# Node logits with keys spread by TensorE and small row transfers, and a finishing stage that begins with tile 0's heads

## The edit

Node logits: the key row is spread by a matmul with a row of ones into PSUM, where VectorE reads it, in place of GpSimd's `partition_broadcast`. The gathers of source and destination rows are done two units of four at a time, in four places instead of two; the table stores are cut in halves along the same dimension and put in rounds 8 to 11, those of destination rows behind the last load of x. VectorE's five pieces of row work and TensorE's turn of the index come one round later. The slot of the last tile isn't cleared before its load of 106 rows, and that load waits only for the slot.

Finishing stage: the first two tiles of `xp` are loaded right after `W_out`; the small loads for the bias and the parameter rows go to ScalarE's queue, with semaphores of their own. VectorE forms the sums and the constants before it copies the turned weights, and splits the bias into its three bf16 parts between the heads of tile 0 and those of tile 1. The bias matmul of each tile is the last of its projection, not the first.

```diff
...
 gf = carve(2 * NG, 1).rearrange("p (k g) -> p k g", k=2)
-key, lt = carve(NG, P), carve(NC * NG, CP).rearrange("p (q g) -> p q g", q=NC)
+ones1 = carve(P, 1)
+lt = carve(NC * NG, CP).rearrange("p (q g) -> p q g", q=NC)
 ui, uf, gu, tu, ti, gc = (carve(NC, CP, dt) for dt in (I32, F32, F32, F32, I32, I32))
...
             if is_last(n, j):
-                sp.wait_ge(x_zero, 1)
+                sp.wait_ge(xl_ready[j], n)
                 sp.dma_start(xin[0:LAST, j], a["x"][(NT - 1) * P:N, :]).then_inc(x_in[j], 16)
...
 
-        def store_source_rows():
-            sp.wait_ge(rows_b, 2)
-            sp.dma_start(lob_d.rearrange("(q p) e -> p q e", p=CP), loRb).then_inc(rows_out, 16)
-            sp.dma_start(hib_d.rearrange("(q p) e -> p q e", p=CP), hiRb).then_inc(rows_out, 16)
-
-        def store_destination_rows():
-            sp.wait_ge(rows_b, 3)
-            sp.dma_start(dlb_d.rearrange("(q p) e -> p q e", p=CP), dlRb).then_inc(rows_out, 16)
+        def store_rows(table, rows, part, made):
+            sp.wait_ge(rows_b, made)
+            units = table[part * CP:(part + 2) * CP, :].rearrange("(q p) e -> p q e", p=CP)
+            sp.dma_start(units, rows[:, part:part + 2]).then_inc(rows_out, 16)
         pipeline(sp, S, NT, [(0, load), (0, plan)],
-                 [(4, (), store_tiles), (5, (), load_tiles), (7, (), store_source_rows), (9, (), store_destination_rows)])
+                 [(4, (), store_tiles), (5, (), load_tiles), (8, (), lambda: store_rows(lob_d, loRb, 0, 2)),
+                  (9, (), lambda: store_rows(lob_d, loRb, 2, 2)), (10, (), lambda: store_rows(hib_d, hiRb, 0, 2)),
+                  (11, (), lambda: store_rows(hib_d, hiRb, 2, 2))])
+        store_rows(dlb_d, dlRb, 0, 3)
+        store_rows(dlb_d, dlRb, 2, 3)
         sp.wait_ge(for_store, 1)
...
         sp.wait_ge(tile_in, 32)
-        sp.wait_ge(rows_out, 48)
+        sp.wait_ge(rows_out, 96)
         sp.wait_ge(stored, 16)
...
         def stats(n, j):
-            if is_last(n, j):
-                dve.wait_ge(xl_ready[j], n)
-                nc.vector.memset(xin[:, j], 0.0).then_inc(x_zero, 1)
             dve.wait_ge(x_in[j], n * 16 + 16)
...
                 for q in range(NC):
-                    nc.vector.tensor_scalar(lt[:, q], key[0:CP], uf[:, q:q + 1], None, ALU.is_lt).then_inc(keys, 1)
+                    nc.vector.tensor_scalar(lt[:, q], psB[0:CP, 0:NG], uf[:, q:q + 1], None, ALU.is_lt).then_inc(keys, 1)
                 dve.wait_ge(keys, 5 + NC)
...
         pipeline(dve, S, NT, [(0, stats), (1, normalise), (0, fold), (0, plan)],
-                 [(5, (), source_rows), (6, (), source_index), (7, (), destination_rows), (8, (), edge_index), (9, (), groups)])
+                 [(6, (), source_rows), (7, (), source_index), (8, (), destination_rows), (9, (), edge_index), (10, (), groups)])
         dve.wait_ge(logits_turned, 1)
...
         nc.gpsimd.iota(gi, [[1, NG]], base=0, channel_multiplier=0).then_inc(iotas, 1)
+        nc.gpsimd.memset(ones1, 1.0).then_inc(iotas, 1)
         nc.gpsimd.iota(ui, [[CP, NC]], base=0, channel_multiplier=1).then_inc(iotas, 1)
...
 
-        def plan(n, j):
-            step = step_of(n, j)
-            if step == 6:
-                pool.wait_ge(keys, 5)
-                nc.gpsimd.partition_broadcast(key, key1, P).then_inc(key_b, 1)
-
-        def source_rows():
+        def source_rows(part):
             pool.wait_ge(edges_in, 64)
             pool.wait_ge(gidx, 2)
-            for q in range(NC):
+            for q in range(part, part + 2):
                 pool.indirect_dma_start(srcRi[:, q], None, src_d, bass.IndirectOffsetOnAxis(ap=gc[:, q:q + 1], axis=0)
...
 
-        def destination_rows():
-            for q in range(NC):
+        def destination_rows(part):
+            for q in range(part, part + 2):
                 pool.indirect_dma_start(dstRi[:, q], None, dst_d, bass.IndirectOffsetOnAxis(ap=gc[:, q:q + 1], axis=0)
                                         ).then_inc(dst_rows_in, 16)
-        pipeline(pool, S, NT, [(0, deviation), (0, plan)], [(3, (), source_rows), (4, (), destination_rows)])
+        pipeline(pool, S, NT, [(0, deviation)], [(3 + k, (), piece) for k, piece in enumerate((lambda: source_rows(0), lambda: source_rows(2),
+                                                                               lambda: destination_rows(0), lambda: destination_rows(2)))])
 
...
 
+        def spread_key(n, j):
+            if isinstance(n, int) and n * S + j == 5:
+                pe.wait_ge(iotas, 3)
+                pe.wait_ge(keys, 5)
+                nc.tensor.matmul(psB[:, 0:NG], ones1, key1, start=True, stop=True).then_inc(key_b, 1)
+
         def turn_index():
...
                 last.then_inc(turned, 1)
-        pipeline(pe, S, NT, [(0, turn), (1, sum_logits)], [(7, (), turn_index)])
+        pipeline(pe, S, NT, [(0, turn), (1, sum_logits), (0, spread_key)], [(8, (), turn_index)])
         for g in range(2):
             pe.wait_ge(kept[g], sum(t // 2 % 2 == g for t in range(0, NT, 2)))
+        pe.wait_ge(keys, 5 + NC)
         for t in range(NT):
...
         sp.dma_start(wo, a["W_out"].rearrange("(k p) i -> p k i", p=P)).then_inc(w_in, 16)
-        for name, to in row.items():
-            sp.dma_start(to[:], a[name].partition_broadcast(P)).then_inc(w_in, 16)
-        sp.dma_start(bhT[:], a["bias_h"].rearrange("h o -> o h")).then_inc(w_in, 16)
-        sp.dma_start(brow[:], a["b_out"].rearrange("(a o) -> a o", a=1)).then_inc(w_in, 16)
-        sp.dma_start(bs1[:], a["bs1"].partition_broadcast(P)).then_inc(w_in, 16)
+        for t in range(2):
+            sp.dma_start(xp[:, t].rearrange("p h o -> p (h o)"), xp_d[t * P:(t + 1) * P, :]).then_inc(xp_in[t], 16)
         for b, bank in enumerate(("sp", "fq")):
...
         def load(t):
+            if t < 2:
+                return
             if t >= R:
...
         nc.vector.memset(ones3[:], 1.0).then_inc(b_ready, 1)
-        dve.wait_ge(w_in, 16 * LOADS)
-        for k in range(KD):
-            dve.wait_ge(wT_turned, k + 1)
-            nc.vector.tensor_copy(woT[:, k], psT[:, k % 2]).then_inc(wT_ready, 1)
-
         nc.vector.tensor_scalar(rsum[:], acc[:, :, HD + 8:HD + 9].to_broadcast([P, NT, H]), -1.0, 1.0, ALU.mult, ALU.add).then_inc(sums_ready, 1)
...
         dve.wait_ge(sums_ready, 3 + H)
-
-        dve.wait_ge(b_summed, 1)
-        nc.vector.tensor_tensor(brow[:], psX[0:1, 0], brow[:], ALU.add).then_inc(b_split, 1)
-        for i in range(3):
-            dve.wait_ge(b_split, 2 * i + 1)
-            nc.vector.tensor_copy(bpart[:, i], brow[:]).then_inc(b_split, 1)
-            dve.wait_ge(b_split, 2 * i + 2)
-            if i < 2:
-                nc.vector.tensor_tensor(brow[:], brow[:], bpart[:, i], ALU.subtract).then_inc(b_split, 1)
 
...
             link(nc.vector.memset(first_row[:, b:b + 1], float(NE * NT * P - 1 + b * REGION * P)))
-        dve.wait_ge(br_in, 32)
+        for k in range(KD):
+            dve.wait_ge(wT_turned, k + 1)
+            nc.vector.tensor_copy(woT[:, k], psT[:, k % 2]).then_inc(wT_ready, 1)
+
+        def split_bias(t):
+            if t:
+                return
+            dve.wait_ge(bias_in, 32)
+            dve.wait_ge(b_summed, 1)
+            nc.vector.tensor_tensor(brow[:], psX[0:1, 0], brow[:], ALU.add).then_inc(b_split, 1)
+            for i in range(3):
+                dve.wait_ge(b_split, 2 * i + 1)
+                nc.vector.tensor_copy(bpart[:, i], brow[:]).then_inc(b_split, 1)
+                dve.wait_ge(b_split, 2 * i + 2)
+                if i < 2:
+                    nc.vector.tensor_tensor(brow[:], brow[:], bpart[:, i], ALU.subtract).then_inc(b_split, 1)
+            dve.wait_ge(rows_in, 64)
+            dve.wait_ge(br_in, 32)
 
...
             dve.wait_ge(idx_ready, k + 1)
-        steps([(5, bias_up), (3, stats_out), (0, heads), (2, add_beta), (3, residual), (6, choose), (6 + SH, add_shared), (7, place)])
+        steps([(5, bias_up), (3, stats_out), (0, heads), (0, split_bias), (2, add_beta), (3, residual), (6, choose), (6 + SH, add_shared), (7, place)])
 
...
     def _(pe):
-        pe.wait_ge(w_in, 16 * LOADS)
+        pe.wait_ge(w_in, 16)
         for k in range(KD):
...
         pe.wait_ge(wT_ready, KD)
+        pe.wait_ge(bias_in, 32)
         for k in range(KD):
...
         pe.wait_ge(b_ready, 1)
-        pe.wait_ge(b_in, 16)
-        pe.wait_ge(ws_in, 64)
 
...
                 pe.wait_ge(y_centred, t - 1)
-            nc.tensor.matmul(psY[:, t % 2], ones3[:], bparts[:], start=True, stop=False)
             for k in range(KD):
-                last = nc.tensor.matmul(psY[:, t % 2], rT[:, t % 2, k * P:(k + 1) * P], woT[:, k], start=False, stop=(k == KD - 1))
-            last.then_inc(y_summed, 1)
+                nc.tensor.matmul(psY[:, t % 2], rT[:, t % 2, k * P:(k + 1) * P], woT[:, k], start=(k == 0), stop=False)
+            if t == 0:
+                pe.wait_ge(b_in, 16)
```

(23 more changed lines are left out.)

## The computation

```python
def gnn(x, edge_index, Wh, att_src, att_dst, bias_h, W_out, b_out, gamma, beta):   # x is the layer norm of the input
    xp = jnp.einsum('ni,hio->hno', x, Wh)
    a_src = jnp.einsum('hno,ho->hn', xp, att_src)
    a_dst = jnp.einsum('hno,ho->hn', xp, att_dst)
    e = leaky_relu(a_src[:, src] + a_dst[:, dst])          # src, dst: edges and one self loop per node
    alpha = segment_softmax(e, dst)
    out_h = segment_sum(alpha * xp[:, src], dst) + bias_h
    y = transpose(out_h).reshape(N, 512) @ W_out.T + b_out
    return layernorm(y) * gamma + beta

x = x + gnn(layernorm(x), ...)
x2 = layernorm(x)
x = x + gelu(x2 @ Ws1 + bs1) @ Ws2 + bs2 + bank_sp(x2) + bank_fq(x2)   # each bank: top-1 of 8 experts, capacity 5120
```

## The kernel as it stood

| | |
|---|---|
| median time | 2809.24 us |
| profiled execution, its own time | 2810.09 us |
| its span | 2808.4 us |
| TensorE, VectorE, ScalarE, GpSimd busy | 85%, 68%, 47%, 58% of the span |
| node logits, first deviation to `as_d` store | 7.97 to 172.55 us |
| GpSimd's `partition_broadcast` | 0.70 us, from 41.06 us, after 6.19 us idle; the next GpSimd instruction comes at 48.89 us |
| VectorE waits for loads of x in this stage | 36.5 us, 13 times |
| finishing stage: first load, `W_out` turned from | 1809.97 us, 1818.30 us |
| TensorE's granted clock, 1820 to 1845 us and 1845 to 2340 us | 0.69 and 0.94 of full speed |

### Its profile

The page is one execution under the profiler, slowest core; times in us unless marked ns, Lnnn a source line. Parts: engine busy times, 40 slices in busy tenths (PEclk is TensorE's granted clock), DMA queues, the critical chain, the costliest instruction groups (busy, mean ns, idle before and its releaser), DMA issues. The chain is left out here.

```text
span 2808.4 us, 64498 instructions
## 1 busy us (share of the span) xinstructions
PE 2398.5 (85%) x16637; PEld 1907.0 (68%) x16638; DVE 1901.7 (68%) x4504; ACT 1311.7 (47%) x3078; POOL 1633.7 (58%) x1729
## 2 busy tenths in 40 slices
PE   4669898798798888888888888789999985999998
PEld 2458898343698788888878888645555543777776
DVE  5659898924897877877777777667777863333332
ACT  1247776012465555555555555344444332444444
POOL 3347777211577777777777777512434444666665
PEclk8889999899799999999999999989999997999999
DMA  5768786374577777777777777634546424975775
GB/s 151 216 202 257 246 253 192 101 151 123 157 201 202 203 203 202 203 203 199 200 201 201 201 205 202 197 117 128 151 127 153 129 68 126 207 152 112 129 134 97
DMA packets 297199, 484.49 MB, mean 173 GB/s; under 512 B 132367, under 2 KB 146879, under 8 KB 297074
## 3 DMA queue, kind: packets, MB, share of 16 engines
q0 software_dynamic: 107280, 287.55, 40.6%
q1 hardware_dynamic: 164128, 154.49, 19.9%
q10 hardware_dynamic: 25686, 41.17, 4.0%
HBM read 404.31 MB, written 83.31 MB: 174 GB/s over the span
## 5 line engine op out<-in xcount | busy, mean ns | idle before, releaser
L951 POOL DMA_INDIRECT g<-xp_d,ix x832 | 829.0, 996 | 263.7 <-issue 207.9
L1050 PE MATMUL psO<-g,wh 128*128 x5568 | 717.0, 280 | 0.0
L1050 PEld LDWEIGHTS psO<-g,wh 128*128 128x128 f32 x5568 | 680.9, 197 | 0.0
L1046 PE MATMUL psO<-first,onehot 128*128 128x137 f32 x1856 | 322.3, 297 | 160.8 <-ACT first L1025 154.4
L1025 ACT ACTIVATE first<-g,first 128x128 f32 x928 | 319.2, 391 | 282.8 <-SPq L932 278.7
L1021 ACT ACTIVATE wh<-onehot,first 128x128 f32<-128x128 f32 x928 | 316.8, 388 | 216.7 <-DVE onehot L982 121.7
L1046 PEld LDWEIGHTS psO<-first,onehot 128*128 128x128 f32 x1856 | 256.9, 196 | 195.7 <-ACT first L1025 187.1
L985 DVE TENSOR_TENSOR wh<-onehot,first 128x512 f32<-128x512 f32 x464 | 321.6, 693 | 48.6 <-DVE onehot L982 0.5
L1002 DVE TENSOR_TENSOR acc<-acc,psO 128x265 f32 x464 | 197.6, 426 | 172.0 <-PE psO L1050 156.2
L647 PE MATMUL psV<-t,loT 128*128 128x196 bf16 x2088 | 247.0, 250 | 35.3 <-issue 23.8
L582 POOL DMA_INDIRECT gs<-as_d,ixC x232 | 224.0, 966 | 74.3 <-issue 70.1
(11 more groups left out here) (279 smaller groups left out, 3546.1 us busy)
## 6 DMA issues: line engine op xcount, KB each, us to landing
x10E<-dlb_d SPq DMA_DIRECT2D x58, 512.0 KB
lob<-lob_d SPq DMA_DIRECT2D x58, 384.0 KB
hib<-hib_d SPq DMA_DIRECT2D x58, 384.0 KB
g<-xp_d,ix POOLq DMA_INDIRECT x832
xT_d<-xT ACTq DMA_DIRECT2D x49, 256.0 KB, 3.6
x10E<-xT_d POOLq DMA_DIRECT2D x49, 256.0 KB
xp_d<-x10E ACTq DMA_DIRECT2D x49, 256.0 KB
xpF<-xp_d SPq DMA_DIRECT2D x49, 256.0 KB
```

Of the source, the lines that this page charges most:

```text
L951: pool.indirect_dma_start(g[:, s, k].rearrange("p h o -> p (h o)"), None, xp_d, bass.IndirectOffsetOnAxis(ap=ix[:, s, k:k + 1], axis=0)).t ...
L1046: nc.tensor.matmul(psO[:, s % 4, 0, 0:HD + 9], onehot[:, w, k], first[:, w, k], start=(k == 0), stop=(k == UT - 1))
L1050: last = nc.tensor.matmul(psO[:, s % 4, bank, at:at + HD], wh[:, w, k, h - 1], g[:, bass.ds(slot_of, 1), k, h].rearrange("p a o -> p (a o) ...
```

## On the chip

New time over old: 0.989, so faster.

The changed kernel takes 2778.47 us (median of 4 runs, 2772.3 to 2783.52) against 2808.62 us for the kernel before in the same sessions (4 runs): a ratio of 0.989, 95% interval 0.9875 to 0.9906, or about 30 us less. The forecast was 2784 us, between 2769 and 2797.

What follows compares the result with a forecast made beforehand. Interruptions of VectorE were taken to set the end of node logits, and late sums and heads to delay the finishing stage's first projection. 8 + 15 - 4 = 19 us plus 6 gave 25 us, 2809 to 2784 us, range 2769 to 2797.

Steps and rivals of the forecast that it cites:

- The key: Node logits: a matmul replaces GpSimd's key broadcast, ending VectorE's waits of 5.47 and 2.76 us; about 8 us less.
- The stores in small pieces: Node logits: stores in quarters, one per round, keep 3 us of the 8.26 us wait for loads of x.
- The gathers in pieces: Node logits: spread row gathers keep 3 us of the 6.08 us wait for x; 8 us gained together with the stores.
- The last load: Node logits, last tile: its load, no longer issued after the clearing, can start four tiles earlier; 7 us of 8.08 saved.
- The 4 us given back to a busy DMA: Node logits: DMA engines already 0.72 busy at 217 GB/s must pass the same bytes in less time; 4 us lost.
- The finishing stage: Start of the finishing stage: sums and constants during the weight load, tile 0's heads before the bias split; about 6 us less.

## Afterwards

### Why the prediction was right, and which of its terms were not

The main cause of the 30 us is that node logits no longer stops its tiles: this stage ends 18.6 us earlier (172.55 to 153.92 us). Two parts make it. With the key spread by TensorE alone the kernel took 2798.74 us against 2805.39, and with gathers and stores in pieces alone 2795.27 us. On VectorE, the engine that sets the pace of the stage, the waits for loads of x fell from 36.5 to 26.0 us, and those for the key and the deviation behind it from 8.2 to 0.7 us. The second cause is the finishing stage: with its part of the change alone the kernel took 2794.19 us. Time, sign and size were forecast (2784 us; measured 2778.47), but some terms missed, and their errors partly cancel.

- The key, forecast at 8 us: right. VectorE, which compares the key, waited 5.47 us for GpSimd's broadcast and 2.76 us for a deviation behind it. With the key alone changed the first wait is 0.74 us, the second gone, tile 9 comes 6.5 us earlier and the last tile 9.4, and the stage ends 8.1 to 10.5 us earlier. The comparison reads from PSUM in 2.33 us where it took 1.48 us from SBUF. The broadcast itself was 0.70 us of work; GpSimd stood idle for 6.19 us before it and for 7.1 us after it, with no instruction to show for it. The Trainium skill (GPSIMD Engine Reference, Instruction dispatch) says that the first call to a freshly loaded kernel pays a load of its code of about 6 us that shows as no instruction; the 6.19 us in front of the broadcast agree with it.
- The stores in small pieces, forecast to leave 3 us of a wait of 8.26 us, a gain of 5: too low. The whole wait went, and with it one of 2.88 us at tile 36. Of 13.6 us of waits for loads between tile 20 and tile 47, 3.7 us are left. With the pieces alone tile 36 came 11.0 us earlier and the last tile 9.0 us. The load of tile 28 was issued behind 464 KB of stores in SyncE's queue and landed 12.1 us later. That run also had VectorE's row work one round later, so the share of the pieces by themselves isn't shown.
- The gathers in pieces, forecast to save 3 us of a wait of 6.08 us at tile 16: wrong. The wait became 7.87 us, and 7.85 us with the pieces alone. What stood ahead of that tile's load was the store of the 464 tile numbers, 4 bytes each: with it moved one round on and the first gathers left in place, tile 16 didn't wait, but tiles 15, 19 and 20 did, and the sum over tiles 15 to 20 stayed 8.1 us. In that run the DMA engines moved 296 GB/s with gathers and no such store in flight, and 109 GB/s in the 5 us behind the store's packets, which points to the store; how store and gathers share in the waits is open. The gathers' own hold on GpSimd, 3.87 us on VectorE before, became 1.78 and 0.66 us.
- The last load, forecast to save 7 us since it can start four tiles earlier: this is the step that failed. Its wait fell only from 8.08 to 6.80 us, and with this part alone the kernel took 2806.36 us against 2805.39. It started 4.3 us earlier beside tile 47, under three tiles of 1.6 us and not four, since its slot is free only then; and it took 10.5 us from issue to use where it had taken 8.05. That is 1.8 us won. An earlier start hides little of a load that is slow by its shape: while the load of 106 rows was alone in flight, 0.12 to 0.13 of 16 DMA engines were busy, two of them, and from issue to use it took 8 to 10.5 us. Cut into 96 and 10 rows, the wait is gone, the logits are stored 10.5 us earlier, and the kernel takes 0.9863 of the time of before and not 0.989 (intervals of 0.9841 to 0.9884 and 0.9875 to 0.9906). The Trainium skill (DMA: Bandwidth & Descriptors, Why a DMA increments its semaphore by 16 and not by 1) says that a DMA runs on the largest number of engines, at most 16, that divides the slowest dimension of both sides. For 106 rows that gives two engines, and the share in the trace agrees; for 96 rows 16 engines.
- The 4 us given back to a busy DMA: not seen as a loss of its own. The 0.72 and 217 GB/s that the prediction took for the stage are those of 30 us in it (110 to 140 us); over the stage the share was 0.59 and rose to 0.66, the rate rose from 173 to 194 GB/s, and with the key alone changed the 6.5 us won at tile 9 were 8.0 us at tile 28. The 1.8 us more before tile 16 and the 2.5 us more of the last load may be such a loss; no run tells. That the stage came out at 18.6 us where 19 us were forecast is luck in part: stores and DMA were better than forecast, gathers and the last load worse.
- The finishing stage, forecast at 6 us: mis-sized. The first projection comes 8.0 us earlier after the stage's first load: 2.5 us since TensorE waits for `W_out` alone, and 5.5 us by the new order on VectorE. In two other kernels with that order it came only 6.2 and 5.2 us earlier, as eight matmuls ahead of it took 5.5 and 5.8 us and not 3.6, at a lower granted clock. And 3.5 us more come from a line that the prediction didn't speak of, the bias matmul put last in each projection: with it put first again the rest of the stage took 515.8 us, as before, and not 512.0.

That the last one works through TensorE's clock is shown by the matmuls behind the first pause (5.57 us at a granted clock of 0.64 against 3.80 us at 0.97). Why the clock comes back earlier behind some pauses and not behind others isn't settled.

### What to carry to other kernels

Look at each wait of the engine that sets the pace, and ask what stood ahead of the transfer in its queue and how many DMA engines that transfer uses: the share of busy DMA engines while it is alone in flight tells it (0.12 is two of 16). A load that is slow by its shape is mended by its shape (96 and 10 rows for 106), not by an earlier start. A stage can come out as forecast while its terms don't: check each wait by itself. A rare GpSimd instruction can cost its neighbours much more than its own duration; where TensorE has time for one matmul, a row of ones spreads a row over the partitions, for 0.85 us more of reading from PSUM here.

### What the hardware showed beyond what was expected

- GpSimd's one broadcast of the key had 6.2 us of idle time before it and 7.1 us behind it, for 0.70 us of work.
- A load of 212 KB on two DMA engines takes 8 to 10.5 us from issue to use, and moves 45 to 51 GB/s while it is alone; the same rows as 96 and 10 were there in 3.7 us. The wait for it also costs TensorE its clock: from the last tile to the store of the logits it took 13.2 us, at a granted clock of 0.63, and 9.8 us at 1.00.
- DMA engines can be 0.98 busy and move only 143 GB/s, when a store of 464 numbers of 4 bytes and gathers of rows have just been issued; 296 GB/s passed at 0.94 in a stretch of the same kernel with gathers and without that store.
- Taking one small matmul (0.38 us at full clock) from the front of each projection to its end took 3.5 to 5 us off a stage of 49 tiles, most of it behind five pauses of TensorE.
